# Softmax of a decoder layer: masking with a negative scale and a running minimum, in place of a running maximum and a separate scaling

## The edit

The masking instruction computes (score + mask)·scale with a running reduction. Its scale was 1 and its reduction the maximum; now the scale is −ATT_SCALE (−X_SCALE in cross attention) and the reduction the minimum, which is already `nmx`. The exponential takes its input with scale −1. VectorE's separate scaling and its waits go, and so does the semaphore `score_sb`; ScalarE waits on the semaphores of the two masked banks, on each ahead of its own three segments.

```diff
-LOW = -3.0e38
+LOW, HIGH = -3.0e38, 3.0e38
...
             def exps(i, h):
-                act.wait_ge(score_sb.sem, score_sb.at(i, h + 1))
...
                 for n, (half, off, width, m, q, br) in enumerate(SEG):
+                    if n in (0, 3):
+
+                        masked = ("s", h, half)
+                        act.wait_ge(plan.free_sem(masked), plan.after(masked, i))
                     a = SEG_AT[n]
                     last = act.activation(pr[:, h % PR_SLOTS, a:a + width], sm[:, h % 2, a:a + width], ACT.Exp,
-                                          bias=nmx[:, h % 2, n:n + 1], scale=ATT_SCALE,
+                                          bias=nmx[:, h % 2, n:n + 1], scale=-1.0,
                                           accum_out=den[:, h % 2, n:n + 1])
...
                 def exps_x(h):
-                    act.wait_ge(score_sb.sem, score_sb.at(i, NH + h + 1))
+                    turns, f, row_ = sx(i, h)
+                    act.wait_ge(turns.free_sem(f), turns.after(f, row_))
...
-                                              ACT.Exp, bias=nmx[:, h % 2, q:q + 1], scale=X_SCALE,
+                                              ACT.Exp, bias=nmx[:, h % 2, q:q + 1], scale=-1.0,
...
                     ins = dve.tensor_tensor_reduce(
                         out=sm[:, h % 2, a:a + width], in0=ps(f)[:, off:off + width],
-                        in1=cmask[:, m:m + width], scale=1.0, scalar=LOW, op0=ALU.add, op1=ALU.max,
-                        accum_out=mx[:, h % 2, n:n + 1])
+                        in1=cmask[:, m:m + width], scale=-ATT_SCALE, scalar=HIGH, op0=ALU.add, op1=ALU.min,
+                        accum_out=nmx[:, h % 2, n:n + 1])
                     if n in (2, 5):
                         ins.then_inc(plan.free_sem(f), 1)
-                dve.wait_ge(plan.free_sem(("s", h, 0)), plan.after(("s", h, 0), i))
-                dve.wait_ge(plan.free_sem(("s", h, 1)), plan.after(("s", h, 1), i))
-                dve.tensor_scalar(nmx[:, h % 2, :], mx[:, h % 2, :], -ATT_SCALE, None, ALU.mult
-                                  ).then_inc(score_sb.sem, 1)
...
-                            in1=fill, scale=1.0, scalar=LOW, op0=ALU.add, op1=ALU.max,
-                            accum_out=mx[:, h % 2, q:q + 1])
+                            in1=fill, scale=-X_SCALE, scalar=HIGH, op0=ALU.add, op1=ALU.min,
+                            accum_out=nmx[:, h % 2, q:q + 1])
                     ins.then_inc(turns.free_sem(f), 1)
-                    dve.wait_ge(turns.free_sem(f), turns.after(f, row_))
-                    dve.tensor_scalar(nmx[:, h % 2, 0:NT], mx[:, h % 2, 0:NT], -X_SCALE, None, ALU.mult
-                                      ).then_inc(score_sb.sem, 1)
```

More of the change, by code:

```diff
@@ L410, in rot_part @@
             return rt3[0:n, :].rearrange("p (a h d) -> p a h d", a=PR_SLOTS, d=HD)
-        mx = sb("mx", [P, 2, 6])
         nmx = sb("nmx", [P, 2, 6])
@@ L453, in attention_stage @@
         ctx_turned = Signal(sem("ctx_turned"), 1)
-        score_sb = Signal(sem("score_sb"), 2 * NH)
         exp_done = Signal(sem("exp_done"), 2 * NH)
```

## The program it belongs to

```python
s = jnp.einsum('bhqd,bhkd->bhqk', q, k) * scale
if causal:
    mask = jnp.tril(jnp.ones((Tq, Tk), dtype=bool))
    s = jnp.where(mask, s, jnp.finfo(s.dtype).min)
return jnp.einsum('bhqk,bhkd->bhqd', jax.nn.softmax(s, axis=-1), v)
```

## The kernel as it stood

| | us |
|---|---|
| median of three runs (1798.73 to 1799.09) | 1798.83 |
| the profiled execution, own time | 1799.56 |
| its span | 1797.8 |
| TensorE (PE) busy | 1725.7 (96%) |
| VectorE (DVE) busy | 1277.8 (71%) |
| ScalarE (ACT) busy | 879.1 (49%) |
| GpSimd (POOL) busy | 1038.8 (58%) |

### Profiler output for the unedited kernel

One profiled execution on the slowest core, in us unless ns is written; L12 is line 12 of the kernel. 1 busy time (PEld: TensorE's weight loads), 2 busy tenths in 40 slices (PEclk: granted clock), 3 DMA queues, 4 the chain that ended last, 5 costly groups with the idle time before them and its releaser, 6 DMA issues. The chain is left out here.

```text
span 1797.8 us, 34083 instructions
## 1 busy us (share of the span) xinstructions
PE 1725.7 (96%) x11512; PEld 1344.3 (75%) x11512; DVE 1277.8 (71%) x4146; ACT 879.1 (49%) x2824; POOL 1038.8 (58%) x1451
## 2 busy tenths in 40 slices
PE   7899999999999999999999889999999999999998
PEld 4576665765765766756756658999899989998997
DVE  4668878878878877877788667766756575657556
ACT  1665856856846946847758662221322132213221
POOL 2454654745645835736646466764766486648653
PEclk9999999999999999999999989999999999999999
DMA  5000000000000000000000102101010101010001
GB/s 176 7 1 8 7 8 7 2 8 7 2 8 7 2 8 7 2 8 7 2 8 2 48 1 71 48 1 47 2 48 1 48 1 48 1 48 1 1 1 48
DMA packets 24670, 33.91 MB, mean 19 GB/s; under 512 B 5104, under 2 KB 20976, under 8 KB 24368
## 3 DMA queue, kind: packets, MB, share of 16 engines
q1 hardware_dynamic: 24496, 31.73, 5.4%
HBM read 29.62 MB, written 2.10 MB: 18 GB/s over the span
## 5 line engine op out<-in xcount | busy, mean ns | idle before, releaser
L2013 POOL TENSOR_TENSOR h_lo<-h_sb,h_hi 128x512 fp32r<-128x512 f32 x256 | 363.6, 1448 | 108.9 <-DVE h_hi L2188 108.9
L2059 ACT ACTIVATE h_sb<-ps_H,b_sb 128x512 f32<-128x512 f32 x256 | 176.7, 690 | 506.6 <-PE ps_H L2225 480.1
L647 POOL TENSOR_TENSOR pr<-pr,rden 128x128 f32<-128x128 f32 (+2 forms) x768 | 307.3, 435 | 117.8 <-DVE rden L1213 117.8
L2188 DVE CAST h_hi<-h_sb 128x512 fp32r<-128x512 f32 x256 | 239.3, 952 | 130.6 <-ACT h_sb L2059 130.2
L853 ACT ACTIVATE pr<-sm,nmx 128x128 f32<-128x128 f32 (+2 forms) x768 | 311.4, 411 | 33.9 <-DVE nmx L1232 33.8
L2225 PE MATMUL ps_Y<-w_hi,h_hi 128*128 128x256 f32 x1024 | 286.7, 280 | 0.0
L2225 PE MATMUL ps_Y<-w_hi,h_lo 128*128 128x256 f32 x1024 | 286.7, 280 | 0.0
L2225 PE MATMUL ps_Y<-w_lo,h_hi 128*128 128x256 f32 x1024 | 286.6, 280 | 0.0
L682 POOL TENSOR_TENSOR pr<-pr,rden 128x256 f32<-128x256 f32 x256 | 151.9, 615 | 172.5 <-DVE rden L1213 172.0
L1224 DVE CUSTOM_DVE_ANT_0 sm<-ps_S,cmask 128x128 f32<-128x128 f32 (+2 forms) x768 | 191.5, 308 | 35.3 <-PE ps_S L1428 19.9
L2225 PE MATMUL ps_H<-x_hi,w_hi 128*128 128x512 f32 x512 | 200.6, 392 | 0.0
(11 more groups left out here) (243 smaller groups left out, 3380.3 us busy)
## 6 DMA issues: line engine op xcount, KB each, us to landing
w_raw<-in_W SPq DMA_DIRECT2D x16, 1024.0 KB, 6.2
xin<-in_x SPq DMA_DIRECT2D x8, 256.0 KB, 3.3
cin<-in_ctx SPq DMA_DIRECT2D x8, 256.0 KB, 2.6
w_kw<-in_wink SPq DMA_DIRECT2D x2, 768.0 KB, 6.7
w_ks<-in_selk SPq DMA_DIRECT2D x2, 768.0 KB, 10.1
out<-x SPq DMA_DIRECT2D x3, 512.0 KB, 2.9
b_sb<-in_b SPq DMA_DIRECT2D x1, 1024.0 KB, 4.5
w_qd<-in_dq SPq DMA_DIRECT2D x1, 576.0 KB, 5.0
```

The costliest lines, as they stand in the source:

```text
L647: last = pool.tensor_tensor(p_, p_, rden[:, h % 2, n:n + 1].to_broadcast([P, width]), ALU.mult)
L2013: pool.tensor_tensor(h_lo[:, s % 2, ht, :], h_sb[:, ht % 4, :], h_hi[:, s % 2, ht, :].bitcast(F32), ALU.subtract).then_inc(lo_sb.sem, 1)
L2059: ins = act.activation(h_sb[:, ht % 4, :], pst[plan.bank(f)][:, :], ACT.Relu, bias=b1[:, 2 * i + s // NCH, ht:ht + 1])
L2188: dve.tensor_copy(h_hi[:, s % 2, ht, :], h_sb[:, ht % 4, :]).then_inc(hi_sb.sem, 1)
```

## Measured

Change in run time: -1.7%.

The changed kernel takes 1767.97 us (median of 4 runs, 1767.12 to 1769.98) against 1798.78 us before (4 runs, 1797.57 to 1799.09): 31 us less. The ratio is 0.9832 (95% interval 0.9815 to 0.9849), which makes it 30 us. The spans of the two profiled executions differ by 31.5 us (1797.8 and 1766.3).

The account below looks back on a forecast made before the run. Only the attention half, to about 1,100 us, could move, with TensorE the limit in its mixed stretches. About 4 us from cross-attention waits, 1.5 from the last row and 0.5 from row starts made 6 us: 1793 us, range 1786 to 1798.5.

Parts of the forecast that it names:

- 88.9 us of busy time: On VectorE: 128 operations of 0.288 us and 128 of 0.406 us go, masking cost unchanged; little of it on the path.
- The three waits: Cross attention: TensorE waits 3.5 and 2.7 us for banks, 1.8 us for transposed probabilities; about 4 us expected back.
- the 0.43 us taken off VectorE: Self-attention heads: ScalarE is never idle, so the saving only lengthens VectorE's 0.20 us wait before the reciprocal.
- the wait for the copy into rot: Self-attention heads: the 6.9 us in which TensorE waits for this copy were to stay.
- The starts of rows: ScalarE's few long waits before exponentials: 1 us each may be won, TensorE mostly has other work; perhaps 0.5 us.
- The last row's cross attention: No other work beside it; chain passes several times through masking, nmx and exponentials, 0.4 us each; about 1.5 us.
- The feared slowing: VectorE running ahead reorders banks and copies, ScalarE's front copies come later, TensorE waits some 5 us more: 1804 us; slower 0.07.

## Review

### Why the prediction was wrong

The kernel was forecast 6 us faster, at 1793 us with a range of 1786 to 1798.5; it is 31 us faster, at 1768.0 us against 1798.8 (30 by the ratio). The direction held, the size did not.

The main cause of the measured outcome is VectorE's time in the stretches where cross attention of one row runs beside the front and the first heads of the next: those seven stretches give 27.7 of the 31.5 us between the two traces. With the removed scaling and its waits put back into the changed kernel, with no engine waiting for the result, it took 1791.9 us, so all but 5 us of the gain went; these 5 us are ScalarE's earlier start, which that kernel keeps. With a reciprocal of the same size in place of that spare scaling it took 1781.2 us, 11 us less. With a reciprocal that did not wait for VectorE's own masking it took 1770.3 us, another 11 us less. The operation itself is then the last 2 us (all by ratios to before, 1797 us when these were measured). These shares belong to this order of taking off; ScalarE's earlier start, taken from the changed kernel instead, was worth 7 to 8 us.

Point by point:

- The change was to take 88.9 us of busy time off VectorE and add nothing. About right: 84.1 us, and the masking kept its mean of 0.308 us among the heads. But this count left out the idle time that the scaling's waits made, 0.04 us in cross attention and 0.12 us among the heads, 128 times each, some 21 us. A spare reciprocal in the scaling's place cost 11 us less once it had no such wait.
- A scaling was priced at 0.29 or 0.41 us, the mean of its row. The mean hid two prices: 0.17 us with GpSimd idle, and otherwise until GpSimd's running instruction ended, 0.39 and 0.57 us on average, and 1.69 at most, where it sat through two of them. A reciprocal of the same size never took over 0.20 us. Changing the one for the other in the kernel with a spare operation won 11 us. The Trainium skill, "SBUF — State Buffer", section "Who interferes with whom", states that a tensor_scalar can enter a mode that uses a port pair which VectorE shares with GpSimd, that whoever issues first has it for the whole instruction, and that "the other **fully blocks**". This trace agrees: the scaling begun at 287.98 us ended at 288.41, GpSimd's instruction at 288.38, and so it was with all 134 stretched scalings.
- In the stretches with cross attention TensorE was taken for the limit, and half of the 8 us in which it waits for the maskings' banks and for transposed probabilities was to come back, 4 us. This is the step that failed: those stretches gave 27.7 us. The three waits gave back 1.0 us. The time came from waits that I had counted as fixed or left out: for the copies of rotated and transposed tiles, which stand behind the masking in VectorE's order or behind the exponentials in ScalarE's (22.4 us in four rows of waits before, 8.5 after), and from waiting too short to show as idle. TensorE's busy time fell by 13.9 us with the same 11,512 matmuls, some 11 us of it in the seven mixed stretches without the clock's part. In a mixed stretch it had been 77.66 of 80.51 us; it is 75.98 of 77.04 now, so a TensorE that looked like the limit was held up. The Trainium skill, "Perfetto Trace Analysis", section "Tensor Engine Instruction (MATMUL, LD_WEIGHTS)", says that the profiler estimates a matmul's end, "so the TE profile time is a model, not a measurement". The fall of busy time at equal work agrees with it.
- Among the heads the 0.43 us taken off VectorE were only to lengthen its wait for ScalarE. Right for the steady run: a head took 2.90 us before and after, and VectorE's wait grew from 0.20 to 0.74 us. Wrong for the wait for the copy into rot, which I had said would stay: 6.9 us fell to 3.1, as part of it lay at the edges of the run of heads. With the heads alone changed the kernel took 1786.0 us, 11 us less, most of it in the mixed stretches; with cross attention alone changed it took 1779.8 us, 16 us less by the ratio.
- The starts of rows, where ScalarE waits, were to give perhaps 0.5 us. Mis-sized. With ScalarE made to wait for the whole head again the kernel took 1775.2 us, 7 to 8 us more, half a microsecond or more in each mixed stretch of its trace; the kernel with the scaling put back puts the earlier start at 5 us.
- The last row's cross attention was to give 1.5 us. It gave 0.8 (50.91 to 50.08 us), with TensorE longer at the lower clock in the trace of before (granted 0.87 against 0.93), so it may have given less.
- The feared slowing by copies that come later (1804 us) did not come: the waits fell. TensorE's order is the same.

TensorE's clock is only a small part of the gain. Some 3 of the 31.5 us between these two traces are two low-clock spells in mixed stretches of before, and such spells fall in other places in other traces of these kernels. But of the executions with the same mean granted clock, 0.992, the kernel before took 1796.7 us (mean of 9) and the changed kernel 1769.0 (mean of 2), still 28 us apart. What stays open is how each of the removed delays on VectorE adds up to the time: the runs give the sum for each kind of delay, not a rule.

### What to carry to other kernels

A small operation between two engines' hand-offs costs what it holds up, not what its row says: look at its shortest and longest duration and at what runs beside it, count the idle time that its waits make, and look at what stands behind it in its engine's order, on both sides of the hand-off. Where such an operation can be had free, here as the scale and the reduction of the masking itself, it is worth more than its share of a 71% busy engine suggests. A TensorE that reads 96% busy can still have time to give: its busy time in the mixed stretches here held some 11 us of waiting, so its list of waits is a lower bound and not the whole price.

### What the hardware showed that I had not expected

- A scaling of 128x2 fp32 elements from SBUF to SBUF took 0.17 us or, with GpSimd multiplying, up to 1.69 us, and whenever it took over 0.22 us (134 times) it ended 0.02 to 0.04 us after a GpSimd instruction. The reciprocal, and the masking that reads PSUM and one tile of SBUF, kept their time beside GpSimd (0.16 and 0.19 us for the reciprocal of 2 and of 6 columns, 0.42 us for the masking of 128x256, either way).
- Waiting for the operation just ahead on VectorE put the next start off by 0.12 to 0.19 us each time, and 256 such waits 11 us of the kernel (1781.2 to 1770.3 us). The Trainium skill, "VectorE: DVE Perf Modes", section "The DRAIN you can't avoid", found in a chain of copies that "the semaphore costs nothing extra here". For these maskings and the small operations behind them the measurement says otherwise, and it decides.
- 256 reciprocals that waited for nothing last 44 us if added up, but raised VectorE's busy time by 17.7 us and the kernel's time by 2. The waits and the stretched scalings raised the busy time by another 67.5 us (1211.4 to 1278.9), left some 21 us idle, and cost 22 us, about one part in four. Whether that is a matter of how much time is taken or of where it falls, these runs do not tell.
